# Graph network kernel: indices of the segment maximum all at once with a ring of four batches, and in the first layer a wait for the group of gathers right ahead

## The diff under test

In the first layer GpSimd, ahead of each group's gathers, waits for the landing of the group right ahead of it, where it waited for that of the group four back. In segment max VectorE makes the indices of all 832 tiles with one copy. The ring holds four batches, each with a semaphore of its own, and GpSimd's loop is unrolled: it waits only until ScalarE has copied the rows that stood in the ring's slot. The loops of ScalarE and TensorE take four batches a turn instead of two, with `fours` in place of `batches`.

```diff
@@ -910,8 +910,8 @@
             for n in range(groups):
                 if n % (part // TB) == 0:
                     pool.wait_ge(idx_s, n // (part // TB) + 1)
-                if n >= 4:
-                    pool.wait_ge(gathered[n % 4], n // 4 * 16 * TB)
+                if n >= 1:
+                    pool.wait_ge(gathered[(n - 1) % 4], ((n - 1) // 4 + 1) * 16 * TB)
                 if n >= DEEP:
                     pool.wait_ge(at_s, n - DEEP + 1)
                 for j in range(TB):
...
+def fours(eng, total, body):
+
+    for j in range(4):
+        body(0, j)
+    with eng.Fori(0, total - 2) as i:
+        for j in range(4):
+            body(i + 1, j)
+    for j in range(4):
+        body(total - 1, j)
...
 def segment_max(nc, m):
 
+    DEEP = 4
     with ExitStack() as ctx:
         sb, ps, sem = makers(nc, ctx, "mx")
-        idx, ring = sb("idx", [P, 2, HB], I32), sb("ring", [P, 2, HB, W40])
+        idx, ring = sb("idx", [P, NT], I32), sb("ring", [P, DEEP, HB, W40])
...
-        gathered, loaded = [[sem("gathered0")], [sem("gathered1")]], [sem("loaded0"), sem("loaded1")]
+        gathered, loaded = [sem(f"gathered{k}") for k in range(DEEP)], [sem("loaded0"), sem("loaded1")]
...
         @block.gpsimd
         def _(pool):
-            gather(nc, m, pool, m.node40, idx, ring, idx_s, gathered, HB, HT // 2)
+            pool.wait_ge(idx_s, 1)
+            for n in range(HT):
+                if n >= DEEP:
+                    pool.wait_ge(held, n - DEEP + 1)
+                for j in range(HB):
+                    t = n * HB + j
+                    pool.indirect_dma_start(ring[:, n % DEEP, j, :], None, m.node40,
+                                            bass.IndirectOffsetOnAxis(ap=idx[:, t:t + 1], axis=0)).then_inc(gathered[n % DEEP], 16)
 
         @block.vector
         def _(dve):
-            def indices(n, h):
-                nc.vector.tensor_copy(idx[:, h, :], slot_field(m, n * HB, HB, SRC)).then_inc(idx_s, 1)
-
...
             def turn(q, h):
                 n = 2 * q + h
-                if inside(n + 2):
-
-                    dve.wait_ge(held, n + 1)
-                    indices(n + 2, h)
                 dve.wait_ge(net_s, n + 1)
...
+            nc.vector.tensor_copy(idx[:, :], m.fields[:, :, SRC]).then_inc(idx_s, 1)
             nc.vector.memset(m.top[:, :, :], 0.0).then_inc(cleared, 1)
             dve.wait_ge(cleared, 1)
-            for h in range(2):
-                indices(h, h)
             batches(dve, HT, 3, 3, turn)
...
-            batches(act, HT, 1, 1, turn)
+            fours(act, HT // 4, turn)
...
         @block.tensor
         def _(pe):
-            def sources(q, h):
-
-                n = 2 * q + h
-                pe.wait_ge(gathered[h][0], (q + 1) * 16 * HB)
+            def sources(q, k):
+
+                n = 4 * q + k
+                pe.wait_ge(gathered[k], (q + 1) * 16 * HB)
                 wait(pe, src_t_s, n)
...
-            batches(pe, HT, 1, 1, turn)
+            fours(pe, HT // 4, turn)
```

More of the change, by code:

```diff
@@ L1369, in _, with sources @@
         def _(act):
-            def sources(q, h):
-                n = 2 * q + h
+            def sources(n, k):
                 act.wait_ge(src_s, n + 1)
-                nc.scalar.copy(src_t[:, h], src_ps[:, :]).then_inc(src_t_s, 1)
-                nc.scalar.copy(m.held[:, bass.ds(n * HB, HB), :], ring[:, h, :, 0:D]).then_inc(held, 1)
+                nc.scalar.copy(src_t[:, k % 2], src_ps[:, :]).then_inc(src_t_s, 1)
+                nc.scalar.copy(m.held[:, bass.ds(n * HB, HB), :], ring[:, k, :, 0:D]).then_inc(held, 1)
             def widened(n):
@@ L1379, in widened, with turn @@
                 nc.scalar.copy(src_w[:, :, :], wide[:, :, :]).then_inc(src_w_s, 1)
-            def turn(q, h):
-                n = 2 * q + h
+            def turn(q, j):
+                n, h = 4 * q + j, j % 2
                 if inside(n + 1):
-                    sources(q + h, 1 - h)
+                    sources(n + 1, (j + 1) % 4)
                     widened(n + 1)
@@ L1402, in sources, with logits @@
                 for j in range(HB):
-                    last = nc.tensor.transpose(src_ps[:, j * P:(j + 1) * P], ring_bf[:, h, j, 2 * D:2 * W40], m.ident_bf[:, :])
+                    last = nc.tensor.transpose(src_ps[:, j * P:(j + 1) * P], ring_bf[:, k, j, 2 * D:2 * W40], m.ident_bf[:, :])
                 last.then_inc(src_s, 1)
-            def logits(q, h):
-                n = 2 * q + h
+            def logits(q, k):
+                n, h = 4 * q + k, k % 2
                 pe.wait_ge(src_t_s, n + 1)
@@ L1413, in logits @@
                 last.then_inc(wide_s, 1)
-                pe.wait_ge(loaded[h], (q + 1) * 32)
+                pe.wait_ge(loaded[h], (2 * q + k // 2 + 1) * 32)
                 wait(pe, logit_s, n)
@@ L1418, in logits, with turn @@
                 last.then_inc(net_s, 1)
-            def turn(q, h):
-                n = 2 * q + h
+            def turn(q, i):
+                n, h = 4 * q + i, i % 2
                 if inside(n + 1):
-                    sources(q + h, 1 - h)
-                    logits(q + h, 1 - h)
+                    sources(q + (i + 1) // 4, (i + 1) % 4)
+                    logits(q + (i + 1) // 4, (i + 1) % 4)
                 pe.wait_ge(run_s, n + 1)
```

## The computation

```python
h = jnp.maximum(_layernorm(x, axis=-1), 0.0)
x = x + _L0_gnn_ref(h, src, dst, edge_type_8, ...)      # first layer
h = jnp.maximum(_layernorm(x, axis=-1), 0.0)
x = x + _L1_gnn_ref(h, edge_attr_16, ..., src, dst)     # attention
...
# first layer: a 16x16 matrix by type times the source's features, summed by target
A = edge_emb[edge_type].reshape(-1, MSG_DIM, HID_DIM)
msg = jnp.einsum('emh,eh->em', A, h[src])
m = jax.ops.segment_sum(msg, dst, num_segments=n_nodes)
...
# attention: 256 logits an edge, and their maximum by target
w_a = (efeat @ W_attn + b_attn).reshape(E, in_f, -1)
e2 = w_a * h[src][:, :, None]
seg_max = jax.ops.segment_max(e2, dst, num_segments=N)
```

## The kernel as it stood

| | |
|---|---|
| time, median of 3 runs | 8466.13 us (8464.07 to 8468.83) |
| the profiled execution: its time, its span | 8469.65 us, 8467.7 us |
| granted TensorE clock, mean of the span | 0.817 |
| gathers of the first layer (L919): count, busy, mean of one | 832, 874.6 us, 1051 ns |
| gathers of segment max (L1257): count, busy, mean of one | 832, 861.2 us, 1035 ns |
| scans of segment max (L1355): count, busy, mean of one | 414, 509.1 us, 1271 ns |

### Its profile

One profiled execution on the slowest core, in us unless ns is written; L12 is line 12 of the kernel. 1 busy time (PEld: TensorE's weight loads), 2 busy tenths in 40 slices (PEclk: granted clock), 3 DMA queues, 4 the chain that ended last, 5 costly groups with the idle time before them and its releaser, 6 DMA issues. The chain is left out here.

```text
span 8467.7 us, 123102 instructions
## 1 busy us (share of the span) xinstructions
PE 5861.8 (69%) x33625; PEld 3958.3 (47%) x33626; DVE 6135.4 (72%) x12788; ACT 1635.0 (19%) x2872; POOL 4459.4 (53%) x4142
## 2 busy tenths in 40 slices
PE   3433333247444477777699999466659699999999
PEld 1333333236444455555455555245524366666555
DVE  5766666547333389998899999889900188888898
ACT  0011111001010144444222222034100022222000
POOL 0377767567777477777477777300000177777100
PEclk9999999955555599999899999677879755555899
DMA  2122222232111233333411111022065311112000
GB/s 97 32 52 53 52 52 52 43 109 70 37 37 37 36 78 80 79 79 79 55 43 44 43 44 43 13 94 98 32 254 205 147 32 31 32 32 32 3 0 1
DMA packets 487779, 514.79 MB, mean 61 GB/s; under 512 B 259365, under 2 KB 389805, under 8 KB 477106
## 3 DMA queue, kind: packets, MB, share of 16 engines
q1 hardware_dynamic: 344198, 446.65, 17.0%
q0 software_dynamic: 132160, 43.97, 6.6%
q10 hardware_dynamic: 11232, 21.73, 0.8%
HBM read 415.02 MB, written 95.99 MB: 60 GB/s over the span
## 5 line engine op out<-in xcount | busy, mean ns | idle before, releaser
L1257 POOL DMA_INDIRECT sh_ring<-node,sh_idx x832 | 859.2, 1033 | 1534.5 <-DVE sh_idx L1893 1275.8
L421 POOL DMA_INDIRECT slots<-rank_staged,rank_row_i x800 | 951.1, 1189 | 412.9 <-issue 214.5
L1505 POOL DMA_INDIRECT slots<-sm_rec,sm_row x832 | 907.7, 1091 | 353.2 <-issue 211.5
L1257 POOL DMA_INDIRECT mx_ring<-node,mx_idx x832 | 861.2, 1035 | 407.0 <-issue 238.4
L919 POOL DMA_INDIRECT mid_ring<-typed,mid_idx x832 | 874.6, 1051 | 259.2 <-issue 253.3
L401 PE MATMUL rank_found<-rank_next_sb,rank_hot_hi_t 25*125 25x128 f32 x1600 | 407.2, 430 | 837.8 <-ACT rank_next_sb L386 827.2
L1615 PE MATMUL sm_sums<-sm_both,sm_hot 128*128 128x512 f32 x1664 | 786.4, 595 | 0.4 <-DVE sm_both L1536 0.2
L401 PEld LDWEIGHTS rank_found<-rank_next_sb,rank_hot_hi_t 25*125 25x125 f32 x1600 | 353.5, 321 | 887.7 <-DVE rank_hot_hi_t L340 887.7
L1124 PE MATMUL mid_sums<-mid_ring,mid_hot_d 128*128 128x17 f32 x1664 | 391.7, 375 | 456.1 <-DMA mid_ring<-typed,mid_idx 456.1
L1124 PEld LDWEIGHTS mid_sums<-mid_ring,mid_hot_d 128*128 128x128 f32 x1664 | 383.3, 312 | 472.6 <-issue 472.6
L2133 PE MATMUL srl_sums<-srl_outer,srl_hot_lo 128*128 128x400 f32 x1664 | 561.4, 501 | 7.4 <-DVE srl_outer L2115 7.4
(11 more groups left out here) (403 smaller groups left out, 13222.2 us busy)
## 6 DMA issues: line engine op xcount, KB each, us to landing
strips<-near SPq DMA_DIRECT2D x76, 1600.0 KB, 11.1
mx_far<-far_row SPq DMA_DIRECT2D x208, 256.0 KB
rank_key_row<-key_rows SPq DMA_DIRECT2D x200, 244.1 KB
near<-adj_whole SPq DMA_DIRECT2D x175, 256.0 KB, 2.0
sm_low<-low_row SPq DMA_DIRECT2D x208, 128.0 KB
sh_low<-low_row SPq DMA_DIRECT2D x104, 256.0 KB, 3.3
feat_t<-mid_out ACTq DMA_DIRECT2D x104, 204.0 KB
mx_feat<-feat_t SPq DMA_DIRECT2D x208, 102.0 KB
```

The lines of the kernel that those rows point to most:

```text
L421: pool.indirect_dma_start(m.slots, bass.IndirectOffsetOnAxis(ap=row_i[:, h, j:j + 1], axis=0), staged[:, h, j, :], None).then_inc(sent[h], 16)
L1257: pool.indirect_dma_start(ring[:, h, j, :], None, table, bass.IndirectOffsetOnAxis(ap=idx[:, h, j:j + 1], axis=0)).then_inc(part, 16)
L1505: pool.indirect_dma_start(m.slots2, bass.IndirectOffsetOnAxis(ap=row2[:, t:t + 1], axis=0), rec2[:, t, :], None).then_inc(ordered, 16)
```

## A guess before measuring

The prediction took GpSimd's issue of gathers to bound both stages: 8466 us before, plus 190 us in the first layer, less 65 us in segment max, gives 8591 us, range 8535 to 8655 us.

## Measured

The changed kernel took 8558.6 us (median of 6 runs, 8543.57 to 8567.48) against 8465.1 us for the kernel before (median of 6, 8459.66 to 8472.26). The profiled execution has a span of 8553.9 us, 86.2 us more than that of before.

A forecast was written before the change was run, and what follows sets the result against it.

The forecast's parts named there:

- the issue is the limit: First layer: the matrix engine waits 79 times, 456.1 us in all, for gathers to land, so GpSimd's issuing sets the pace.
- the landing right ahead was hidden so far: First layer: GpSimd awaited the landing of four groups back, long done; the next gather started 0.30 us behind the last.
- each group would show it: First layer: awaiting the newest landing opens a pause before 103 groups, 175 to 206 us, all on the path.
- The pause: First layer: 1.6 us to the landing plus restart, less 0.30 us, adds 1.7 to 2.0 us a group; 190 us taken.
- 0.4 to 0.7 us to start again: First layer: estimated time GpSimd needs to resume after a landing, counted in each group's growth.
- The gain of segment max: Segment max: 65 us saved, some 59 us of it from index waits; matrix engine's 108.8 us of gather waits bound it.
- What it was to remove: Segment max: 105 of GpSimd's 106 waits for indices, 93.2 us, leaving ordinary gaps of 0.33 us; VectorE's small index copies too.
- the bound behind it: Segment max: the four gathers of a batch still need 5 us, which limits the saving taken to 65 us.
- the prediction's first premise: Both stages: the gathers that GpSimd issues set the pace, in segment max as in the first layer.

## Looking back

### Why the prediction was right in direction and range, and wrong in its two sizes

**The main cause is the wait for the landing of the group of gathers right ahead, in the first layer.** With that wait alone the kernel took 8574.14 us where the kernel before took 8436.48 us on the same chip, 137.7 us more. With the wait moved one group further back, and segment max changed, it took 8400.99 us, as fast as with the wait four back. GpSimd's issue sets the pace of this layer, so each pause in it goes to the end: with a pause at every second group (on another chip) the gathers' stretch was 79 us longer than without, with all of them 136 us. The prediction said so: the issue is the limit, the landing right ahead was hidden so far, and each group would show it. That step held.

**The pause was sized too large, and a side effect was missed.** The prediction counted 1.6 us from the end of a group's last issue to its landing, and 0.4 to 0.7 us to start again: 1.7 to 2.0 us more for each of 103 groups, 190 us. No row of the trace before showed the 0.4 to 0.7 us. In the trace after, a landing comes 2.4 us after an issue has begun, and the next gather starts 2.71 us after the last one began (2607.97 and 2610.68 us), so the restart takes about 0.3 us, no more than the gap between any two gathers. On one chip GpSimd's idle time ahead of these gathers was 258.8 us with the wait two groups back and 416.7 us with the wait right ahead, 157.9 us more, or 1.53 us a group. Against that its busy time fell from 870.5 to 848.4 us, 22.1 us, which the prediction did not have; 157.9 - 22.1 = 135.8 us, and the stretch grew by 135.7 us. The Trainium skill, on its page "DMA: Bandwidth & Descriptors", section "Anatomy of one DMA — SWDGE (gpsimd) path", gives a fixed cost of about 2.0 us a transfer, most of it spent until the last byte is confirmed. The trace agrees nearly, with 2.2 us at least and 2.4 us in the median.

**The gain of segment max was sized too large, 65 us forecast.** That change alone gave 37.9 us (8398.55 against 8436.48 us, with runs from 8373.8 to 8410.82 us); with the wait two groups back it gave 35.5 us on the same chip. The first pair of traces shows some 60 us. What it was to remove did go: GpSimd's waits for indices fell from 106 to the one ahead of the first gather, and TensorE's waits for gathers from 108.8 to 45.5 us (34.4 and 27.8 us of them ahead of the first batch). The first step that failed is the bound behind it, that four gathers need 5 us. GpSimd now hardly waits for anything in that stage, and a batch takes it 5.36 us all the same (1114.1 us by 208), as a gather lasted 1035 ns on average, not its median of 944 ns, and 1062 to 1066 ns in three other runs of the same code.

The second is the prediction's first premise, that GpSimd's gathers set the pace of this stage too. In the trace before, 2930 to 4150 us, VectorE waited 35.6 us in all for the inputs of its product (total us, times, longest):

```profile
DVE mx_logit L1350 <- ACT mx_src_w L1379: 26.6, 27, 2.0
...
DVE mx_logit L1350 <- PE mx_net L1417: 9.0, 8, 1.5
```

For the most part it went through its own order, in which stood 208 index copies of 0.17 us, with 35.5 us of idle time ahead of them. A batch took 5.68 us there, from the scans of the fifth to those of the 189th, and 5.37 us in the trace after. VectorE's other work takes 5.30 us a batch, as the run with one input of the scan in PSUM shows, in which it hardly waited for rows. So gathers of 5 us a batch would not have brought the stage below that either. How much of the gain is the index copies that left VectorE's order, and how much the waits that left GpSimd's, no run took apart.

**What makes those gathers long is VectorE's scan.** In the trace after, 194 of 195 gathers that started within the first of a batch's two scans were held until it ended, and ended about 0.8 us behind it. With one input of the scan in PSUM, none of 255 was held, and the stage took 1145.5 us instead of 1183.6 us on the same chip. GpSimd and VectorE run in step there, so each batch has a gather that falls into the scan. The Trainium skill, page "SBUF — State Buffer", section "SBUF: two separate sides", tells of a port pair that VectorE and GpSimd share and that the instruction which gets it first holds to its end; by its rule a VectorE instruction with two inputs in SBUF holds the pair against a GpSimd instruction that reads SBUF. The traces agree, where a gather, whose indices lie in SBUF, is taken as such an instruction: the scan and the one-hots, with both inputs in SBUF, hold gathers, while the product and the subtraction, with one input in PSUM, hold none of 396. The same section says of a `tensor_tensor` that it did not stall a DMA which GpSimd issues. Here the one-hot, which is one, held all 170 gathers that started in it, and the measurement decides.

**The same holding is likely behind the 22 us of the first layer.** Of the gathers that started within its bf16 one-hot, and more than 0.13 us ahead of its end, 84 of 85 lasted over 1 us in the trace before (2000 to 2800 us), and 27 of 32 in the trace after (2000 to 2900 us): with the pauses, fewer gathers fall into it. No run moved that one-hot, so this was argued and not shown.

Put together, 190 - 65 = 125 us were forecast and 137.7 - 37.9 = 99.8 us measured part by part; the full change measured 93.5 us. Both terms were too large, and their errors, 52 and 27 us, cancelled in part. That the total came out near was in part luck. The depth of the ring, which the change names, is worth little: with two batches in place of four the change of segment max was worth 31.3 us (8542.82 against 8574.14 us with the wait alone) instead of 35.5 to 37.9 us, and the stage took 1182.8 us, against 1176.9 and 1180.0 us in two runs with four on the same chip.

Two things stay open. No run separates the unrolled gathers from the indices made at once. And why the same code of segment max ran at 1035 ns a gather in one trace and at 1062 to 1066 ns in three others was not tested.

### What to carry to other kernels

Where the engine that issues gathers sets the pace, a wait for the newest landing costs the landing's tail each time, here 1.5 us of idle time for each of 103 groups; one group further back it cost nothing that shows, as the issue of a group covers the landing. To bound a stage by its gathers, take the mean of a gather and not its median, add up the work of the engine that uses the rows as a second bound, and look at which VectorE instruction the long gathers start in. If that one reads both inputs from SBUF, moving one of them to PSUM can free the gathers, as it did here, but they may then meet the next such instruction.

### What the runs showed of the hardware that was not expected

- A gather's issue is held by a VectorE instruction that is in progress when it starts, and then needs about 0.8 us from that instruction's end (0.81 us behind the scan, by half of the row of two scans). This goes for the scan (194 of 195) and the one-hot (170 of 170 in the run with the scan's input in PSUM), with both inputs in SBUF. For a scan with one input in PSUM it is 0 of 255.
- GpSimd restarts from a wait for a landing as fast as it goes from one gather to the next: 0.3 us behind the landing, and at the same moment as the matmuls that waited for it (2610.66 and 2610.68 us).
- A scan of 512 columns takes as long with an input from PSUM (1268 ns) as with both from SBUF (1271 ns).
